# Turning the rows of two feed-forward layers by VectorE blocks and DMA instead of by TensorE

**Trace summary.** One profiled execution on the slowest core, in us unless ns is written; L12 is line 12 of the kernel. 1 busy time (PEld: TensorE's weight loads), 2 busy tenths in 40 slices (PEclk: granted clock), 3 DMA queues, 4 the chain that ended last, 5 costly groups with the idle time before them and its releaser, 6 DMA issues.

```text
span 362.3 us, 12675 instructions
## 1 busy us (share of the span) xinstructions
PE 352.5 (97%) x5002; PEld 159.5 (44%) x5002; DVE 264.0 (73%) x659; ACT 228.3 (63%) x419; POOL 210.3 (58%) x445
## 2 busy tenths in 40 slices
PE   8989999998999999999999999999999999999996
PEld 6733423442335533364335533355234643532364
DVE  4666576876787975879676985879758785678773
ACT  3377577576766477755777377764777466578623
POOL 7595237359753898148853599248881582236541
PEclk9999999999999999999999999999999999999999
DMA  7017016300541027100350016200270004500001
GB/s 215 6 29 179 3 28 156 80 3 2 116 119 33 2 61 183 52 4 31 91 146 31 4 40 161 69 28 2 71 186 11 3 31 111 124 31 4 0 4 60
DMA packets 14105, 22.70 MB, mean 63 GB/s; under 512 B 2528, under 2 KB 3808, under 8 KB 14048
## 3 DMA queue, kind: packets, MB, share of 16 engines
q1 hardware_dynamic: 11456, 17.83, 20.0%
q10 hardware_dynamic: 2592, 4.07, 3.4%
HBM read 3.54 MB, written 2.10 MB: 16 GB/s over the span
## 4 chain that ended last, share of the span: by engine, by line
PE 84%; POOL 5%; DVE 5%; ACT 2%; issue 2%; DMA 1%; POOLq 0%; ACTq 0%; DVEq 0%
PE o_bank L734 30%; PE scores L711 14%; PE pre_bank L655 10%; PE pre_bank L648 9%; PE post_bank L648 9%; PE post_bank L655 5%; PE scores L655 3%; PE pre_bank L641 2%; DVE probs L1284 1%; ACT probs L1017 1%; POOL norm_x_rs L1317 1%; PE post_bank L641 1%; DMA pre_x<-in_x_dram 1%; PE o_bank L635 1%; POOL u L1345 1%
## 5 line engine op out<-in xcount | busy, mean ns | idle before, releaser
L1284 DVE TENSOR_SCALAR probs<-scores 128x512 f32<-128x512 f32 x235 | 150.6, 678 | 62.6 <-PE scores L711 60.6
L1017 ACT ACTIVATE probs<-scores 128x512 f32<-128x512 f32 x264 | 142.2, 596 | 57.3 <-PE scores L711 55.6
L734 PE MATMUL o_bank<-probs,v_op 128*32 128x512 f32 x1024 | 135.5, 601 | 1.0 <-ACT probs L1017 0.4
L711 PE MATMUL scores<-q_op,k_op 32*128 32x512 f32 x499 | 69.2, 495 | 0.5 <-DVE q_op L1221 0.4
L711 PEld LDWEIGHTS scores<-q_op,k_op 32*128 32x128 f32 x499 | 27.5, 181 | 80.7 <-issue 59.7
L734 PEld LDWEIGHTS o_bank<-probs,v_op 128*32 128x32 f32 x1024 | 23.3, 108 | 35.8 <-issue 35.2
L910 ACT ACTIVATE pre_y<-pre_bank,b_sum,col_consts 128x512 f32<-128x512 f32 x28 | 21.8, 778 | 22.6 <-PE pre_bank L655 22.6
L648 PEld LDWEIGHTS post_bank<-w,post_y 128*32 128x32 f32 x960 | 26.6, 110 | 11.8 <-issue 11.3
L648 PE MATMUL post_bank<-w,post_y 128*32 128x128 f32 x960 | 31.1, 273 | 0.0
L648 PE MATMUL pre_bank<-w,pre_y 128*32 128x128 f32 x960 | 29.9, 273 | 0.0
L648 PEld LDWEIGHTS pre_bank<-w,pre_y 128*32 128x32 f32 x960 | 26.2, 110 | 7.9 <-issue 5.5
(11 more groups left out here) (173 smaller groups left out, 442.9 us busy)
## 6 DMA issues: line engine op xcount, KB each, us to landing
k_op<-k_parts SPq DMA_DIRECT2D x62, 128.0 KB, 2.7
q_op<-q_parts SPq DMA_DIRECT2D x62, 128.0 KB, 2.7
out_dram<-o_rows ACTq DMA_DIRECT2D x7, 256.0 KB, 2.0
pre_x<-in_x_dram ACTq DMA_DIRECT2D x6, 256.0 KB, 2.6
w_int<-in_L_ffn_fc_q_dram SPq DMA_DIRECT2D x2, 256.0 KB, 3.8
rows<-in_lines_dram ACTq DMA_DIRECT2D x1, 256.0 KB, 5.9
s_rows<-in_L_ffn_fc_scales_dram SPq DMA_DIRECT2D x1, 256.0 KB, 6.3
wqk<-in_w_qk_dram SPq DMA_DIRECT2D x1, 256.0 KB, 6.5
```

The costliest lines, as they stand in the source:

```text
L711: mm(score_bank(b, s, i, j), k_op[rows, g, P * kt:P * (kt + 1)], q_op[rows, g, :], start=True, stop=True).then_inc(scores_done[i], 1)
L734: last = mm(o_bank[pair][VW * j:VW * (j + 1), :], v_op[:, kt, heads_of(g).start + 2 * j, :], probs[:, s % 2, j, :], start=(odd == 0 and kt ...
L1017: activation(probs[:, s % 2, 2 * i + j, :], score_bank(b, s, i, j), ACT.Relu).then_inc(probs_done[i][j], 1)
L1284: v.tensor_scalar(probs[:, s % 2, 2 * i + j, :], score_bank(b, s, i, j), 0.0, None, ALU.max).then_inc(probs_done[i][j], 1)
```

**Starting point.**

- time, median of 3 runs: 365.14 us (364.57 to 365.54)
- profiled execution: its time, its span: 364.41 us, 362.3 us
- granted TensorE clock, mean: 1.0
- busy: TensorE, weight loads: 352.5 us (97%), 159.5 us (44%)
- busy: VectorE, ScalarE, GpSimd: 264.0 us (73%), 228.3 us (63%), 210.3 us (58%)
- chain that ended last: PE 84%, POOL 5%, DVE 5%, ACT 2%, issue 2%, DMA 1%
- DMA: 22.70 MB, 14105 packets, mean 63 GB/s

**Reference program.**

```python
def _L0_attn_ref(x, w_qkv, w_out, b_out, gamma, beta):
    q, k, v = split(x @ w_qkv)                      # 16 heads, HD = 8
    scores = einsum('bhqd,bhkd->bhqk', q, k) / sqrt(HD)
    w = relu(scores)
    attn = w / (sum(w, axis=-1, keepdims=True) + KERN_EPS)
    out = einsum('bhqk,bhkd->bhqd', attn, v)
    y = x + out @ w_out + b_out
    return layernorm(y) * gamma + beta

def _L0_ffn_ref(x, ...):
    h = layernorm(x) * ln_gamma + ln_beta
    y = silu(h @ dequant(fc1) + fc1_bias)           # 128 -> 512
    return x + 0.5 * (y @ dequant(fc2) + fc2_bias)  # 512 -> 128

x = x + 0.5 * _L0_ffn_ref(_layernorm(x), ...)       # the kernel's stage "pre"
x = x + _L0_attn_ref(_layernorm(x), ...)
x = x + 0.5 * _L0_ffn_ref(_layernorm(x), ...)       # the kernel's stage "post"
```

**Modification.** For batches 2 to 7 of `pre` and 1 to 5 of `post` (11 of the 16 turns) the transposes on PE and the copy by ACT are gone. In their place DVE transposes `h` in 32x32 blocks into `blocks`, SP stores `blocks` to an internal DRAM tensor, waits until that has landed, and reads it back by four transfers, each into 32 partitions of `t`. The token order within `t` is another than before, so the fc2 products of these batches take other slices (`by_quarter`). The orders of all engines are moved.

```diff
+TURN_DONE = 16 * HG
+PRE_BY_DMA, POST_BY_DMA = range(2, B), range(1, B - 2)
...
 PE_ORDER = [
-    ([], ["pre.fc1.0@1"]),
     ([], ["pre.fc1.1@1"]),
-    ([], ["post.op@-1", "pre.fc1.2@1"]),
-    ([], ["pre.fc1.3@1"]),
-    ([], ["pre.fc2.0@1", "pre.fc2.1@1"]),
+    ([], ["pre.fc1.2@1"]),
+    ([], ["post.op@-1", "pre.fc1.3@1"]),
+    ([], ["pre.fc2.0@1"]),
+    ([], ["pre.fc2.1@1"]),
     (["pre.fc2.2@1", "pre.fc2.3@1"], []),
     ([], ["post.fc2.0@-2"]),
     ([], ["post.fc2.1@-2"]),
     ([], ["post.fc2.2@-2"]),
     (["post.fc2.3@-2"], []),
-    (["pre.uT@1", "post.hT@-1"], []),
-    (["pre.k@1"], ["post.fc1.0@-1"]),
-    (["pre.q@1"], ["post.fc1.1@-1"]),
-    ([], ["post.fc1.2@-1"]),
-    ([], ["pre.v@1"]),
-    (["post.fc1.3@-1"], ["pre.hT@2"]),
+    (["pre.uT@1"], []),
+    (["pre.k@1"], []),
+    (["pre.q@1"], ["post.fc1.0@-1"]),
+    ([], ["post.fc1.1@-1"]),
+    ([], ["pre.v@1", "post.fc1.2@-1"]),
+    (["post.fc1.3@-1"], ["pre.fc1.0@2"]),
 ]
...
 DVE_ORDER = [
     ["oT.1@-1", "den.1@-1"],
     ["a.1@-1", "aT@-1"],
     ["post.y@-1", "post.y_stats@-1"],
-    [],
+    ["pre.turn@2"],
     [],
     ["post.x2@-1", "post.x2_stats@-1"],
     ["pre.x1@1"],
     ["pre.x1_stats@1"],
+    ["post.turn@-1"],
+    ["post.out@-2"],
     ["oT.0", "den.0"],
-    ["post.out@-2"],
-    ["a.0", "pre.x_stats@2"],
     ["pre.k_lo@1"],
     ["pre.q_lo@1"],
-    [],
-    [],
+    ["a.0"],
+    ["pre.x_stats@3"],
     [],
 ]
...
 POOL_ORDER = [
-    ["v_in.2"],
-    ["post.u_bias"],
-    ["post.y_stats@-1", "post.y_gamma@-1"],
...
+    "v_in.2", "post.u_bias", "pre.x_stats@2", "pre.x_apply@2", "post.y_stats@-1", "post.y_gamma@-1", "post.x2_stats@-1",
+    "post.x_apply@-1", "v_in.3", "pre.x1_stats@1", "pre.u_apply@1", "post.xr@-1", "pre.x1_beta@1", "pre.xr@2",
+    "v_in.0@1", "v_in.1@1"
 ]
...
+                self.blocks = sb(f"{n}_blocks", [P, HG, P])
+                self.past = nc.dram_tensor(f"{n}_past", (P, HG, P), F32, kind="Internal").ap()
...
+            def turn(st, b):
+
+                sp.wait_ge(st.turned, st.turns(b))
+                sp.dma_start(st.past, st.blocks[:, :, :]).then_inc(st.left, 16)
+                sp.wait_ge(st.left, 16 * st.turns(b))
+                sp.wait_ge(st.full, st.after("fc1.3", b - 1))
+                for j in range(HG):
+                    sp.dma_start(st.t[VW * j:VW * (j + 1), :].rearrange("c (i e) -> c i e", i=HG),
+                                 st.past.rearrange("(i c) j e -> c i j e", i=HG)[:, :, j, :]).then_inc(st.t_in, 16)
+
             def iteration(b):
-                n, per = b + 1, len(PRE_FILLS)
+                n = b + 1
+                if n > 0 and b + 2 in pre.by_dma:
+                    turn(pre, b + 2)
+                if b - 1 in post.by_dma:
+                    turn(post, b - 1)
                 for g in range(NG):
...
-            def by_tokens(into, tokens, t, w, start, stop):
+            def by_tokens(into, tokens, t, w, start, stop, by_quarter=False):
 
                 for j in range(HG):
-                    part = slice(P * t + VW * j, P * t + VW * (j + 1))
+                    first = P * j + VW * t if by_quarter else P * t + VW * j
+                    part = slice(first, first + VW)
...
+                    if f == 0 and b in st.by_dma:
+
+                        pe.wait_ge(st.t_in, TURN_DONE * st.turns(b))
+                        if st is post:
+                            pe.wait_ge(y_done, b + 1)
...
+                elif what == "turn":
+                    st = pre if stage == "pre" else post
+                    dve.wait_ge(st.rows, b + 1)
+                    if st.turns(b) > 1:
+                        dve.wait_ge(st.t_in, TURN_DONE * (st.turns(b) - 1))
+                    v.transpose(st.blocks[:, :, :].rearrange("p j (t c) -> p t j c", t=TT),
+                                st.h[:, :, :].rearrange("p t (j c) -> p t j c", c=VW)).then_inc(st.turned, 1)
```

More of the change, by code:

```diff
@@ L65 @@
     ([], ["pre.v@1"]),
-    ([], ["pre.hT@2"]),
     ([], ["pre.fc1.0@2"]),
+    ([], ["pre.fc1.1@2"]),
 ]
 PE_SECOND = [
+    ([], ["pre.fc1.2@1"]),
+    ([], ["pre.fc1.3@1"]),
+    ([], ["post.op@-1", "pre.fc2.0@1"]),
+    ([], ["pre.fc2.1@1"]),
+    ([], ["pre.fc2.2@1"]),
+    (["pre.fc2.3@1"], []),
+    ([], []),
+    ([], []),
+    ([], []),
+    (["pre.uT@1"], []),
+    (["pre.k@1"], ["post.hT@-1"]),
+    (["pre.q@1"], ["post.fc1.0@-1"]),
+    ([], ["post.fc1.1@-1"]),
+    ([], ["pre.v@1"]),
+    ([], ["post.fc1.2@-1"]),
+    (["post.fc1.3@-1"], ["pre.fc1.0@2"]),
+]
+PE_ORDER = [
     ([], ["pre.fc1.1@1"]),
@@ L147 @@
     [],
-    [],
+    ["pre.load_x@3"],
     ["pre.uT@1"],
@@ L152 @@
     ["pre.v@1"],
-    ["pre.hT@2"],
     ["pre.fc1.0@2"],
+    ["pre.fc1.1@2"],
 ]
 ACT_SECOND = [
-    ["pre.fc1.1@1"],
     ["pre.fc1.2@1"],
-    ["pre.fc1.3@1", "pre.load_x@2"],
+    ["pre.fc1.3@1", "pre.load_x@3"],
+    [],
     [],
@@ L164 @@
     [],
-    ["post.hT@-1"],
-    ["post.fc1.0@-1"],
+    [],
     ["pre.uT@1"],
-    ["pre.k@1", "post.fc1.1@-1"],
-    ["pre.q@1", "post.fc1.2@-1"],
+    ["pre.k@1", "post.hT@-1"],
+    ["pre.q@1", "post.fc1.0@-1"],
+    ["post.fc1.1@-1"],
     ["pre.v@1"],
-    ["post.fc1.3@-1"],
-    ["pre.hT@2"],
+    ["post.fc1.2@-1"],
+    ["post.fc1.3@-1", "pre.fc1.0@2"],
 ]
 ACT_ORDER = [
-    ["pre.fc1.0@1"],
     ["pre.fc1.1@1"],
-    ["pre.fc1.2@1", "pre.load_x@2"],
-    ["pre.fc1.3@1"],
+    ["pre.fc1.2@1"],
+    ["pre.fc1.3@1", "pre.load_x@3"],
+    [],
     ["post.y_apply@-1"],
@@ L184 @@
     [],
[L185 to L190, removed]
+    ["post.store@-2", "pre.uT@1"],
+    ["pre.k@1"],
+    ["pre.q@1", "post.fc1.0@-1"],
+    ["post.fc1.1@-1"],
+    ["pre.v@1", "post.fc1.2@-1"],
+    ["post.fc1.3@-1", "pre.fc1.0@2"],
 ]
@@ L225 @@
     [],
-    ["pre.x1@1"],
+    ["pre.turn@2", "pre.x1@1"],
     ["pre.x1_stats@1"],
@@ L240 @@
     ["post.y@-1", "post.y_stats@-1"],
-    [],
-    [],
[L243 to L247, removed]
-    [],
[L249 to L252, removed]
+    ["pre.turn@2"],
+    [],
+    ["pre.x1@1"],
+    ["pre.x1_stats@1"],
+    ["post.x2@-1", "post.x2_stats@-1"],
+    ["oT.0", "den.0"],
+    ["a.0"],
+    ["pre.k_lo@1"],
+    ["pre.q_lo@1"],
+    [],
+    [],
+    ["pre.x_stats@3"],
     [],
@@ L301 @@
 POOL_START = [
-    "post.u_bias", "v_in.2", "pre.x_stats@2", "v_in.3", "pre.x1_stats@1", "pre.u_apply@1", "pre.x_apply@2",
-    "v_in.0@1", "v_in.1@1", "pre.x1_beta@1", "pre.xr@2"
+    "post.u_bias", "v_in.2", "pre.x_stats@2", "pre.x_apply@2", "v_in.3", "pre.x1_stats@1", "pre.u_apply@1",
+    "pre.xr@2", "v_in.0@1", "v_in.1@1", "pre.x1_beta@1"
+]
+POOL_SECOND = [
+    "v_in.2", "post.u_bias", "pre.x_stats@2", "pre.x_apply@2", "post.y_stats@-1", "post.y_gamma@-1", "pre.x1_stats@1",
+    "pre.u_apply@1", "v_in.3", "post.x2_stats@-1", "post.x_apply@-1", "pre.x1_beta@1", "post.xr@-1", "pre.xr@2",
+    "v_in.0@1", "v_in.1@1"
 ]
 POOL_ORDER = [
-    ["v_in.2"],
-    ["post.u_bias"],
-    ["post.y_stats@-1", "post.y_gamma@-1"],
[L309 to L321, removed]
+    "v_in.2", "post.u_bias", "pre.x_stats@2", "pre.x_apply@2", "post.y_stats@-1", "post.y_gamma@-1", "post.x2_stats@-1",
+    "post.x_apply@-1", "v_in.3", "pre.x1_stats@1", "pre.u_apply@1", "post.xr@-1", "pre.x1_beta@1", "pre.xr@2",
+    "v_in.0@1", "v_in.1@1"
 ]
@@ L393, in build, with __init__ @@
         class Stage:
-            def __init__(self, n, fills, buffers):
-                self.fills = fills
+            def __init__(self, n, fills, by_dma, buffers):
+                self.fills, self.by_dma = fills, by_dma
                 self.two_x = [sb(f"{n}_x{i}", [P, TT, D]) for i in range(buffers)]
@@ L407, in __init__, with fills_of, base, after @@
                 self.rows, self.rows_by_t, self.res = sem(f"{n}_rows"), sem(f"{n}_rows_by_t"), sem(f"{n}_residual")
+                self.blocks = sb(f"{n}_blocks", [P, HG, P])
+                self.past = nc.dram_tensor(f"{n}_past", (P, HG, P), F32, kind="Internal").ap()
+                self.left = sem(f"{n}_left")
+                self.turned, self.t_in = sem(f"{n}_turned"), sem(f"{n}_t_in")
             def x(self, b):
                 return self.two_x[b % len(self.two_x)]
-            def n(self, fill):
-                return self.fills.index(fill) + 1
+            def fills_of(self, b):
+                return [fill for fill in self.fills if not (fill == "hT" and b in self.by_dma)]
+            def base(self, b):
+                return sum(len(self.fills_of(i)) for i in range(b))
+            def after(self, fill, b):
+                return self.base(b) + self.fills_of(b).index(fill) + 1
+            def turns(self, b):
+                return self.by_dma.index(b) + 1
+            def rows_read(self, b):
+                return (self.turned, self.turns(b)) if b in self.by_dma else (self.full, self.after("hT", b))
             def n_at_edge(self, fill):
@@ L474, in filled @@
             n = st.n_at_edge(fill)
-            return (st.full_a, n) if h == 0 else (st.full, len(st.fills) * (0 if st is pre else B - 1) + n)
```

(65 more changed lines are left out.)

23 lines of the change are left out of this document (3 added, 20 removed).

**Forecast.** TensorE was taken to bound the kernel where the change acts. The terms summed to 365.1 - 7.0 + 3.0 = 361.1 us; as stalls may partly hide, the likeliest case was 360.6 us, range 358.0 to 364.0 us.

**Effect.** The kernel needs nearly the same time, 0.46% less.

| | before | after |
|---|---|---|
| time, median of 5 runs | 365.04 us (364.57 to 365.54) | 363.29 us (362.82 to 363.65) |
| ratio | | 0.9954, 95% interval 0.9939 to 0.9968 |
| span of the profiled execution | 362.3 us | 361.4 us |
| busy, TensorE | 352.5 us | 348.4 us |
| busy, VectorE; ScalarE | 264.0; 228.3 us | 269.6; 224.1 us |

The change is faster by 1.75 us, 0.5%, where 4.5 us were forecast. Both profiles show a granted clock of 1.0.

The account below looks back on a forecast made before the run.

Parts of the forecast that it names:

- TensorE bounds the kernel: Where the change acts: TensorE busy 97% of the span, on the last-ended chain of waits for 84%, steps nearly gapless.
- 44 transposes at 0.16 us: Transposes taken off TensorE in both layers: 0.16 us each, about 7.0 us in all, nearly all on the path.
- VectorE's block transposes: 11 block transposes added on VectorE, about 0.71 us each, 7.8 us in all, mostly in steps that have room.
- The way through DRAM: Store, issue and landing: 7 to 8 us; for the last layer, from step 8 to fc1.0 in step 12, just fits.
- q waits for the low part of k: Steps 10 to 12: nothing left between k and q; with step 10's shortage, 0.5 us for each of five batches.
- a shortage in step 10: Step 10: TensorE has only u's turn, about 2.0 us, beside VectorE's 2.6 us; shares the 0.5 us per batch.
- The empty step of batch 1: Batch 1 gets an additional empty step, taken to cost 0.5 us.
- the search for new waits: Time given back around steps 10 to 12 and in batch 1: 3.0 us in all.
- its allowance for hidden stalls: Stalls may partly hide, so the likeliest time was put at 360.6 us instead of the summed 361.1 us.

**Why the forecast was wrong: a wait that the new order makes in step 15.**

**The main cause.** The change was forecast to save 4.5 us (360.6 us) and saved 1.75 us (363.29 against 365.04 us). The changed order puts `post.fc1.2`, a piece of the last layer, behind v at the end of step 14 of a batch's 16 steps, and `post.fc1.3` ahead of the values of step 15. Both use the one bank of the stage, and only the scores stand between them on TensorE, so TensorE waits 0.47 us for ScalarE's silu of `fc1.2` (0.78 us), and step 15 takes 3.68 in place of 3.16 us. In six batches that is 3.1 us. With `fc1.2` and v exchanged in the changed kernel, so that v fills the time of the silu, it took 359.44 us, and the time between its first and last scores fell by 3.3 us. The old kernel with the new order alone, and no turn by DMA, took 369.37 us against 364.57 us, and showed the same waits. So most of the expected gain was made and then given back by the order, not by the turn through VectorE and DMA.

Point by point:

- *TensorE bounds the kernel, and what is taken off it comes out of the time.* Right. All middle steps follow each other on TensorE, and with six turns of the first layer alone by DMA the kernel took 360.71 us against 364.57 us.
- *44 transposes at 0.16 us are 7.0 us of the path.* Too large. Four transposes that stand behind four others (the turn of u) lengthened their step by 0.44 us only, and four that stand alone at a step's end by 0.58 to 0.61 us: step 10 went from 2.46 to 2.02 us, and step 15 is 2.87 us with them where one piece alone takes 2.29 us. Six times 0.6 and five times 0.44 are 5.8 us. The forecast divided the busy time of a group by its count. In the old kernel's trace the first transpose of a set of eight took 327 ns and the second started 0.16 us behind it; the others took 273 ns and started 0.11 us apart, so the second four add 4 x 0.11 = 0.44 us.
- *VectorE's block transposes (0.71 us each) have room.* Right, 0.70 us each, 7.7 us in all, and no step became longer by one.
- *The way through DRAM takes 7 to 8 us and just fits.* It fits, with more room than that: from the start of the last layer's store to the landing of its last load it took 5.9 to 7.1 us in the five batches, and `fc1.0` started 8.8 us after the start of the store, with no wait. Issuing the four loads took 1.7 to 2.3 us for this layer, where the forecast had 2.5 us. With `fc1.0` a step earlier the rows came too late in two batches of five, and the step was longer by 1.3 and 0.9 us.
- *q waits for the low part of k, 0.5 us in five batches.* Right in kind, 0.29 us each, 1.45 us in all: step 12 takes 3.45 us, and 3.15 us where `fc1.0` stands between k and q. It was put together with a shortage in step 10 that did not come: the last relu of step 10 in batch 3 ended at 169.14 us, and the next scores started at 169.22 us, right behind the values.
- *The empty step of batch 1 costs 0.5 us.* About right, 0.4 us, but batch 1 gained twice that elsewhere, which was not forecast. (Batches 0 and 1 together went from 78.81 to 78.53 us. Two turns less, 1.2 us, one piece more, 0.87 us, and 0.52 us in step 15 would make it 79.0 us; it is 0.47 us less, a gain of 0.87 us in step 2 and a loss of 0.4 us in steps 6 to 10, where the empty step and moved pieces were not told apart.) Before, in its step 1, a sum of 128x32 on VectorE took 1.31 us, and TensorE's scores behind it stretched to 1.38 us; after, with GpSimd's pieces moved, it took 0.23 us, and step 2 fell from 4.04 to 3.17 us.
- *The step that failed* is the search for new waits. The forecast gave back 3.0 us, all of it around steps 10 to 12 and in batch 1, and put step 15 at nothing without a reason; there the kernel lost 3.1 us. The search looked at one pair of fills that share a bank, k and q, and not at the other such pairs that the diff moves, `fc1.2` and `fc1.3`; the diff shows the one behind v and the other ahead of the values.

The sum with what was measured: -5.8 for the turns, -0.5 for batch 1, +3.1 in step 15, +1.45 in step 12, together -1.75 us; between first and last scores the kernel became 1.71 us shorter. Without the wait in step 15 the kernel was 5.1 us faster than the old one (359.44 against 364.57 us), near the 4.5 us of the forecast, but that is in part luck: the forecast had the gain of the turns 1.2 us too high, and the loss in steps 10 to 12 and batch 1 some 1.5 us too high, 2.5 us after its allowance for hidden stalls, against 1.45 us less the 0.5 us that batch 1 gained.

The Trainium skill, page "SBUF — State Buffer", section "Who interferes with whom", says that a VectorE instruction with two SBUF inputs contends with a GpSimd instruction that reads SBUF, and calls the pair of ports that they share an exclusive lock. The trace agrees in the long sum: it has two SBUF inputs, it started 0.03 us behind GpSimd's addition, and it ended at 63.44 us, 0.05 us behind the end of that addition (63.39 us). It does not agree everywhere: after the change the same sum took 0.23 us while GpSimd scaled 128x128 pieces of `pre_x`, which lie in SBUF too, and 0.21 to 0.24 us wherever it met such an instruction. So in these traces only some of GpSimd's instructions that read SBUF held the sum up. In the last line of the first of these two views the fourth weight load of the scores waits for VectorE's relu, which stands behind the sum. The lines of batch 1 before, and behind them the same sum and scores after:

```profile
62.13 1.31 DVE L1085 TENSOR_TENSOR den<-o_t,kern_eps 128x32 f32<-128x32 f32 x1
...
62.10 1.29 POOL L1380 TENSOR_TENSOR pre_xr<-pre_xr,b_quarter 128x512 f32<-128x512 f32 x1
...
64.13 1.38 PE L711 MATMUL scores<-q_op,k_op 32*128 32x512 f32 x4
...
65.01 0.18 PEld L711 LDWEIGHTS scores<-q_op,k_op 32*128 32x128 f32 x1 [0.41 <-DVE probs L1284]
```

```profile
62.63 1.77 POOL L1382 TENSOR_SCALAR pre_h<-pre_x,norm_x_rs,norm_x_shift 128x128 f32<-128x128 f32 x4 [0.18 <-POOL norm_x_shift L1358]
...
63.14 0.23 DVE L1117 TENSOR_TENSOR den<-o_t,kern_eps 128x32 f32<-128x32 f32 x1
...
65.13 0.50 PE L746 MATMUL scores<-q_op,k_op 32*128 32x512 f32 x4
```

No run moved that addition alone, so its share of the gain is read from the traces. All runs with the changed order of GpSimd have the short sum and a step 2 of 3.17 us. The old kernel with the new order on TensorE and ScalarE alone has the long sum, 1.31 us, and a step 2 of 4.04 us.

**What to carry to other kernels.**

When pieces of work are moved in an order that one engine bounds, list every pair that uses the same bank, and for each add up what stands between the two on the bounding engine, against the time of the engine that empties the bank: here 0.43 us of scores against 0.78 us of silu cost 3.1 us, more than the 2.2 us that turning the last layer's rows elsewhere was worth. Price a group of instructions by what its step gets shorter without it, not by busy time over count. A way through DRAM is free while its longest landing fits, not its median; where it must be given slack, use a piece of another stage to fill the gap between two fills of the same bank.

**What the runs showed that was not expected.**

- Four 128x128 transposes are worth 0.44 us behind others of their kind and about 0.6 us alone.
- A load of 64 KB back from DRAM landed in 1.8 to 3.9 us over the runs; the longest was in the run with `fc1.2` and v exchanged. Four of them are issued within 3 us, and with the last layer's fills one step earlier the first of each four landed in 1.8 to 1.9 us and the last in 2.3 to 3.6 us. The Trainium skill, page "SBUF — State Buffer", section "The DMA setup-cost knee", gives 2 us plus the bytes at 436 GB/s; an estimate by that page for 64 KB is 2.15 us. The trace agrees in the medians, 2.0 and 2.4 us here, and not in the longest landing, which is over it by about 1.75 us.
- A sum of 128x32 on VectorE took 1.31 us in place of 0.21 us while GpSimd added two 128x512 operands, once in the kernel before. That step was 0.87 us longer on TensorE than in every run with GpSimd's new order.
